# Picking the spill entries later in a tile's period, with a wait between a tile's two groups of own gathers

## What was changed

VectorE's three picking steps move from the first chunk of a period to behind the second, in the third. ScalarE writes the spill columns and the spill matrix behind the owner copy instead of behind the first check. GpSimd waits, between the two groups of own gathers of a tile, until that tile's spill has been brought.

```diff
                 for s in range(OWN):
+                    if s == CHUNKS and t < BATCH:
+                        pool.wait_ge(brought, t + 1)
                     gather(slot(b, s), idx[:, b, s:s + 1], own_gathered[b][s // CHUNKS])
...
                 if t < TILES:
                     check(t, 0)
-                if t >= 2:
-                    spill_columns(t - 2)
-                    spill_matrix(t - 2)
                 if 1 <= t <= TILES:
                     roots(t - 1)
...
                     check(t, 2)
                 if 1 <= t <= TILES:
                     copy_owner(t - 1)
+                if t >= 2:
+                    spill_columns(t - 2)
+                    spill_matrix(t - 2)
                 if t < TILES:
                     check(t, 3)
...
                     low_words(p)
-                if pick:
-                    find_entry(q)
                 if scan:
                     find_values(t, 0)
                 if small:
                     values(p)
-                if pick:
-                    take_entry(q)
                 if scan:
                     find_places(t, 0)
                 if small:
                     counts(p)
-                if pick:
-                    sum_entry(q)
...
                     own_columns(p)
                     pay_columns(p)
+                if pick:
+                    find_entry(q)
                 if scan:
                     fold(t, 2)
                 if small:
                     heads(p)
+                if pick:
+                    take_entry(q)
                 if scan:
                     find_values(t, 2)
                 if small:
                     incs(p)
+                if pick:
+                    sum_entry(q)
```

## The computation

```python
h = jnp.maximum(_layernorm(x, axis=-1), 0.0)
mask = adj > 0
head = mask.astype(adj.dtype)
head = head / jnp.maximum(jnp.sqrt(jnp.sum(head * head, axis=-1, keepdims=True)), 1e-12)
inc = adj + head
out = x + (inc @ h) / jnp.sum(inc, axis=-1, keepdims=True)
```

## The kernel as it stood

| of the kernel before | |
| --- | --- |
| time, median of 3 runs | 1348.4 us (1346.49 to 1350.98) |
| profiled execution: its time / its span | 1350.99 us / 1349.2 us |
| VectorE busy | 1134.0 us (84%) |
| TensorE matmul busy | 989.7 us (73%) |
| ScalarE busy | 940.8 us (70%) |
| GpSimd busy | 795.0 us (59%) |
| moved by DMA | 491.59 MB, mean 364 GB/s |
| VectorE waiting for the brought spill (find_entry) | 122.5 us |
| ScalarE waiting ahead of the owner copy | 234.1 us |
| TensorE waiting for x_residual | 136.9 us |
| GpSimd waiting for the spill columns | 170.3 us |

### One profiled run, no edit

How to read it: one execution, slowest core, us unless ns; L and a number is a source line. 1 busy time by engine, 2 the same in 40 slices (tenths; PEclk the granted TensorE clock), 3 DMA queues, 4 the chain that set the end, 5 groups by cost and what they waited for, 6 DMA issues and landing times.

```text
span 1349.2 us, 14852 instructions
## 1 busy us (share of the span) xinstructions
PE 989.7 (73%) x2900; PEld 494.9 (37%) x2932; DVE 1134.0 (84%) x2588; ACT 940.8 (70%) x1840; POOL 795.0 (59%) x807
## 2 busy tenths in 40 slices
PE   0005588788878987878988878798888888878804
PEld 0003244344444433444444434444344444434402
DVE  5679968899889889888998899979998988999262
ACT  4657667777877677877777768867777877778221
POOL 1006746766666666666666667667666666776603
PEclk9999898898989888988898889989888999889957
DMA  8999999999999999999999999999999999997511
GB/s 347 427 421 401 398 348 399 401 386 402 384 399 396 390 369 393 381 394 390 388 402 394 378 400 384 397 385 376 400 396 396 391 388 388 390 400 242 149 59 48
DMA packets 155472, 491.59 MB, mean 364 GB/s; under 512 B 27070, under 2 KB 27070, under 8 KB 151224
## 3 DMA queue, kind: packets, MB, share of 16 engines
q1 hardware_dynamic: 92672, 335.57, 63.7%
q0 software_dynamic: 62704, 155.02, 31.2%
HBM read 510.92 MB, written 33.82 MB: 404 GB/s over the span
## 4 chain that ended last, share of the span: by engine, by line
DMA 39%; PE 25%; DVE 15%; issue 11%; ACT 5%; SPq 3%; POOL 2%; DVEq 0%; ACTq 0%; POOLq 0%
DMA x_residual<-in_x_dram 33%; PE acc L1043 18%; DVE cand_word L644 5%; PE acc L1037 4%; DMA h_scratch<-gathered_rows 4%; DVE folded L639 3%; SPq L304 2%; PE pbrought L1020 2%; ACT gathered_rows L469 2%; DVE cand_index L648 2%; POOL gathered_rows L405 2%; ACT junk L482 1%; ACT spill_matrix L531 1%; SPq L313 1%; DMA adj_tile<-in_adj_dram,bad_row_number 1%
## 5 line engine op out<-in xcount | busy, mean ns | idle before, releaser
L405 POOL DMA_INDIRECT gathered_rows<-h_scratch,slot_column x520 | 523.5, 1007 | 291.3 <-issue 157.9
L1043 PE MATMUL acc<-gathered_rows,diag 128*128 128x512 f32 x1040 | 524.0, 651 | 4.1 <-DMA gathered_rows<-h_scratch,slot_column 2.4
L482 ACT ACTIVATE junk<-adj_tile,zero_unit 128x2048 bf16<-128x2048 f32 x256 | 510.9, 1996 | 4.3 <-DMA adj_tile<-in_adj_dram 4.2
L405 POOL DMA_INDIRECT gathered_rows<-h_scratch,spill_column x260 | 264.2, 1016 | 235.1 <-ACT spill_column L523 170.3
L1043 PEld LDWEIGHTS acc<-gathered_rows,diag 128*128 128x128 f32 x1040 | 224.2, 216 | 299.4 <-issue 297.8
L648 DVE FIND_INDEX8 cand_index<-cand_word,folded 128x8 uint32<-128x1024 f32 x256 | 311.4, 1217 | 0.0
L644 DVE MAX8 cand_word<-folded 128x8 f32<-128x1024 f32 x256 | 311.1, 1215 | 0.1
L639 DVE SCALAR_TENSOR_TENSOR folded<-adj_tile 128x1024 f32<-128x1024 f32 x256 | 310.4, 1212 | 0.0
L1051 PE MATMUL acc<-gathered_rows,spill_matrix 128*128 128x512 f32 x520 | 234.1, 593 | 0.9 <-DMA gathered_rows<-h_scratch,spill_column 0.9
L1037 PE MATMUL acc<-x_residual,ident 128*128 128x512 f32 x130 | 104.9, 901 | 149.7 <-DMA x_residual<-in_x_dram 136.9
L517 ACT ACTIVATE owner<-powner,last_lane_half 128x512 f32<-128x512 f32 x64 | 43.9, 687 | 234.1 <-PE powner L1006 120.5
(11 more groups left out here) (137 smaller groups left out, 659.2 us busy)
## 6 DMA issues: line engine op xcount, KB each, us to landing
adj_tile<-in_adj_dram SPq DMA_DIRECT2D x256, 1024.0 KB, 15.1
gathered_rows<-in_x_dram SPq DMA_DIRECT2D x16, 1024.0 KB, 8.9
h_scratch<-gathered_rows SPq DMA_DIRECT2D x16, 1024.0 KB, 6.8
x_residual<-in_x_dram SPq DMA_DIRECT2D x64, 256.0 KB
out_dram<-out_tile SPq DMA_DIRECT2D x64, 256.0 KB
gathered_rows<-h_scratch,slot_column POOLq DMA_INDIRECT x520
gathered_rows<-h_scratch,spill_column POOLq DMA_INDIRECT x260
adj_tile<-in_adj_dram,bad_row_number POOLq DMA_INDIRECT x1, 12.5
```

What stands on the lines that cost most here:

```text
L405: nc.gpsimd.indirect_dma_start(out=into, out_offset=None, in_=h[:, :], in_offset=bass.IndirectOffsetOnAxis(ap=column, axis=0), bounds_chec ...
L482: nc.scalar.activation(junk[:, n % 2].rearrange("p (j c) -> p j c", j=2), both[:, :, half], ACT.Relu, bias=zero_unit[:], scale=-UP, accum_ ...
L1043: last = nc.tensor.matmul(acc[t % 2][:], diag[:, t % 2, s], slot(t % 2, s), start=False, stop=False)
```

## A guess before measuring

Full DMA was the floor, 18.0 us a tile; loop terms 10.16, 2.20 to 3.64, 3.67, 0.42, 0.69 gave 17.1 to 18.6, estimated 18.8. Over some 62 tiles, 50 us more: 1398, given as 1395 us, range 1338 to 1440.

## Timing with the edit

Slower: a run takes 26.0% more time than it did.

The changed kernel takes 1701.24 us (median of 8 runs, 1700.54 to 1702.56) against 1349.61 us before in the same comparison: ratio 1.2604, 95% interval 1.2589 to 1.2619. It is slower by 352 us, 5.5 us for each of the 64 tiles.

What follows compares the result with a forecast made beforehand.

Steps and rivals of the forecast that it cites:

- one turn of the loop: Spill columns round to the next spill columns: terms sum to 17.1 to 18.6 us, estimated at 18.8 us a tile.
- a loop of one period where there was one of two: ScalarE writes spill columns right behind the next tile's owner copy, closing a one-period loop; 0.8 us over 18.0 a tile.
- GpSimd's new wait: On GpSimd: should hardly bind; spill brought a few microseconds after the owner copy, GpSimd reaching the wait some eleven after.
- the landing of the gathers: From the start of the fourth own gather to its rows' arrival: 2.20 to 3.64 us with quiet queues.
- full queues: DMA queues under load: said to lengthen the landing and the products, with no size of their own.
- The way round the loop: Spill columns, spill gathers, first four own gathers of the next tile, own products on TensorE, owner, owner copy, spill columns.
- the lower clock: On TensorE: said, together with full queues, to lengthen landing and products (3.67 us); no size of its own.
- no gain from VectorE's shorter waits: VectorE's 122.5 us of waiting for the brought spill should mostly go, with little gain expected.
- the full DMA: DMA engines taken all the time mid-run (share 1.02, 388 GB/s): a floor of 18.0 us a tile, hardly moved.

## Review

### Why the prediction was wrong

The direction was right, and so was its reason; the time, forecast at 1395 us with 1440 as the upper bound, was 1701. The forecast put one turn of the loop at 18.8 us for a tile; the turn measured is 23.9.

**The main cause.** ScalarE's move of the spill columns behind the owner copy closes a loop that needs one whole turn for each tile: spill columns, four spill gathers, their landing, the spill products, the next offsets, the own products, the owner, its copy, and again spill columns. The turn takes 23.9 us against 18.0 us before. With all of the change kept and the spill columns put ahead of finishing the tile, the kernel took 1349.0 us, 1.0002 of the kernel before (0.9986 to 1.0018); with ScalarE's move alone, and nothing else of the change, it took 1645.8.

**Right: a loop of one period where there was one of two.** The forecast said that ScalarE's move closes a loop that comes back one tile later, and that GpSimd's new wait is harmless. Without the wait the kernel took 1700.9 us against 1701.2 with it.

**Wrong: the landing of the gathers.** This is the term that was mis-sized most. It was put at 2.20 to 3.64 us, from rows near the end of the run, where few transfers were left, and for "full queues" and a lower clock together the estimate went only 0.2 us above the upper end of its sum. In the middle of the run, 7.18 us pass from the start of the last spill gather to the spill products. The trace after holds the comparison: the last loads of adjacency are issued from 1543.44 us on, and the next turn goes (timeline):

```profile
1563.93 0.20 ACT L525 ACTIVATE spill_column<-entry 128x4 uint32<-128x4 f32 x1
...
1569.85 1.24 POOL L405 DMA_INDIRECT gathered_rows<-h_scratch,spill_column  x1 [0.30 <-issue]
...
1572.33 6.28 PE L1053 MATMUL acc<-gathered_rows,spill_matrix 128*128 128x512 f32 x8 [3.80 <-DMA gathered_rows<-h_scratch,spill_column]
...
1578.45 0.28 PE L1001 MATMUL poff<-spill_rank,lanes_before 128*128 128x1 f32 x2
...
1583.97 0.20 ACT L525 ACTIVATE spill_column<-entry 128x4 uint32<-128x4 f32 x1
```

2.48 us from the last spill gather to the products, and a turn of 20.04 us: with the adjacency loads gone the landing gives back 4.7 us. All turns agree: in the 58 with loads the landing takes 6.5 to 7.7 us, in the three behind them 2.5. But even the quiet turn is 2.0 us above the 18.0 of before; over 62 tiles that would be some 1475 us (an estimate), so the landing is not the whole miss.

In the middle of the run the gathers and the loads always meet, and it is ScalarE's order that makes them meet: the check that follows the spill columns, when it ends, frees the adjacency buffer, and the next loads start at once (timeline):

```profile
826.54 0.22 ACT L484 ACTIVATION_READ_ACCUMULATOR junk<-adj_tile,zero_unit 128x1 f32 x1
...
826.83 7.74 SPq L304 DMA_DIRECT2D adj_tile<-in_adj_dram  x4
```

These four loads are issued between 826.83 and 834.57, the first of them 3.28 us after the spill columns, as in every turn with loads; the spill gathers start at 824.51 to 829.46, and their rows are there at 836.64. That the loads lengthen the landing is read from the turns with and without them; no run took the loads away by themselves. The Trainium skill, page "DMA: Bandwidth & Descriptors", section "Anatomy of one DMA — SWDGE (gpsimd) path", gives a DMA issued from GpSimd a fixed cost of about 2.0 us plus its bytes, for the 256 KB of a gather 2.6 us by its formula (an estimate); the 2.48 us of the quiet turn agree, the 7.18 us under load do not. Its section "SWDGE vs HWDGE vs iDMA" says that each DMA engine takes turns between the queues of the two kinds, which would bear on a gather that meets a burst of loads; no run here shows the turns.

**Wrong: the way round the loop.** The forecast closed the loop through the first own gathers of the next tile. But TensorE has the spill products of the tile ahead of the next offsets and the next owner, so the loop goes through them: landing, 5.33 us from the products to the next offsets, and then the own products all the same. With the measured 7.18 us for the landing the forecast's own sum would be 22.1 us; the other 1.8 of the 23.9 are this longer way, with some 1.0 in it by which the first spill gather is drawn out. By the trace after, the way through the own gathers is almost as long: their fourth starts 11.35 us after the spill columns, with the same landing their rows would be there at 18.5 us (an estimate), and TensorE takes up the own products at 19.5. So the wrong route cost between 1 and 2 us a turn, the landing 3.5 to 5.0.

**Named, but given no price: the lower clock.** The spill products follow 8.50 us of waiting. The windows view after, of the wait, of the products' first and second half, and of what follows:

```profile
828.14:836.64 8.50, 0.00 (x1) 0.03 (x1) 7.04 (x17) 5.10 (x9) 6.84 (x6) 0.61 0.96 348
836.64:839.40 2.76, 2.75 (x4) 1.21 (x5) 0.29 (x1) 0.00 (x0) 2.00 (x2) 0.50 1.00 395
839.40:842.10 2.70, 2.70 (x8) 1.23 (x7) 0.00 (x0) 0.00 (x0) 2.00 (x2) 0.83 1.01 386
842.10:852.50 10.40, 8.44 (x24) 3.63 (x23) 9.38 (x22) 9.00 (x21) 3.44 (x3) 1.00 0.59 214
```

The granted clock is 0.50 (1.2 GHz, the lower of two levels) in the first half of the products and 1.00 (2.4 GHz) after them: eight matmuls take 5.49 us, where the first own products, at the full clock, take 3.60. The pages of the profile, after and before, have the whole run (busy us, mean ns of one, idle us before):

```profile
L1053 PE MATMUL acc<-gathered_rows,spill_matrix 128*128 128x512 f32 x520 | 361.3, 858 | 473.9 <-DMA gathered_rows<-h_scratch,spill_column 473.9
...
L1051 PE MATMUL acc<-gathered_rows,spill_matrix 128*128 128x512 f32 x520 | 234.1, 593 | 0.9 <-DMA gathered_rows<-h_scratch,spill_column 0.9
```

Over 65 groups of eight that is 5.56 us for a group where the products wait, and 3.60 before, where they do not. So about 1.9 us of a turn are the lower clock on the spill products, a part of what the longer way costs. That the ring's own waiting brings the lower clock fits these rows; no run changed the waiting alone.

**Right: no gain from VectorE's shorter waits.** The forecast expected little from them, with the full DMA behind. With the spill columns placed so that the ring is open, and the picks still late, VectorE waited 79.9 us for what was brought, against 122.5 before, and the time did not move: the DMA share was 1.02, and 392 GB/s went through, as before (1.02, 390 over the same stretch). That the full DMA is the floor fits both, and was not tried by itself.

### What to carry to other kernels

Before moving an operation on an engine that works in order, follow its result through the others until it comes back to the same engine, and count how many tiles later it arrives: a ring that comes back one tile later sets the period by its own length, however idle every engine is. Size such a ring with the times of the stretch where it runs, above all the landing of gathers beside other traffic (7.2 us here, 2.5 us in quiet). Where the operation must be late, put it at least ahead of the first step of the same period that waits for the ring; here that place in ScalarE's order was worth 352 us.

### What the runs showed of the hardware

A gather that GpSimd begins while VectorE's fold runs is not over until 0.9 us after that fold. The timeline after, VectorE's folds and GpSimd's gathers (those of the turn from 823.55 us on start at 824.51, 829.46 and 834.90):

```profile
824.46 1.22 DVE L641 SCALAR_TENSOR_TENSOR folded<-adj_tile 128x1024 f32<-128x1024 f32 x1
...
828.61 1.21 DVE L641 SCALAR_TENSOR_TENSOR folded<-adj_tile 128x1024 f32<-128x1024 f32 x1
...
834.44 1.21 DVE L641 SCALAR_TENSOR_TENSOR folded<-adj_tile 128x1024 f32<-128x1024 f32 x1
```

The folds end at 825.68, 829.82 and 835.65, and the three gathers, of 2.03, 1.24 and 1.61 us, end 0.86, 0.88 and 0.86 us later; a gather that meets no fold takes 1.00 us. From 200 to 1300 us of that trace 138 gathers began during a fold, and all but one, which began with its fold, ended 0.8 to 1.0 us after it; gathers begun during VectorE's other long steps (the 8 largest, their places) took 1.00 us. In the trace of the kernel before, a gather that began 0.12 us ahead of a fold was undisturbed:

```profile
714.85 1.00 POOL L405 DMA_INDIRECT gathered_rows<-h_scratch,slot_column  x1 [0.30 <-issue]
...
714.97 1.21 DVE L639 SCALAR_TENSOR_TENSOR folded<-adj_tile 128x1024 f32<-128x1024 f32 x1
```

The Trainium skill, page "GPSIMD Engine Reference", section "8. Key points", says that GpSimd shares its way to SBUF with VectorE and contends with VectorE instructions that have two SBUF inputs; the fold has two, and the trace agrees, with 1.03 us for the gather at 824.51. In the ring that microsecond counts once for each tile: with the late picking the first spill gather takes 2.03 us, with ScalarE's move alone 1.00.
